# Attention over 100,000 edges: TensorE makes one gathered tile in 16 instead of one in 20

### What is the reference?

```python
def _gatv2(h, src, dst, n, Wl, bl, Wr, br, att, bias):
    H, C = att.shape
    xl = (h @ Wl + bl).reshape(n, H, C)
    xr = (h @ Wr + br).reshape(n, H, C)
    x_i = xl[dst]
    x_j = xr[src]
    e = jax.nn.leaky_relu(x_i + x_j, NEG_SLOPE)
    logit = jnp.einsum('ehc,hc->eh', e, att)
    m = jax.ops.segment_max(logit, dst, num_segments=n)
    ex = jnp.exp(logit - m[dst])
    den = jax.ops.segment_sum(ex, dst, num_segments=n)
    alpha = ex / (den[dst] + 1e-16)
    out = jax.ops.segment_sum(alpha[..., None] * x_j, dst, num_segments=n)
    return out.reshape(n, H * C) + bias
...
for Wl, bl, Wr, br, att, bo, g, be in layers:
    h_new = gelu(_layer_norm(_gatv2(h, src, dst, n, Wl, bl, Wr, br, att, bo), g, be))
    h = h + h_new if h.shape == h_new.shape else h_new
```

### What does the change do?

One tile in 16 is picked (the last of every fourth quad), 50 in an attention instead of 40, so that 750 instead of 760 are gathered. Two instead of four of them are made before the steps. In each of the first 12 blocks the pieces of a fourth tile are compared by VectorE in the last group, and TensorE multiplies them within the softmax of that block into another PSUM bank (`late`, beside `sums`); ScalarE stores that tile after its exponential. The last two blocks are written out on TensorE instead of looped. With the constants of this change `IDLE` is 0.

```diff
-PICK = 5
-PER = 3
-FIRST = 4
+PICK = 4
+PER = 4
+FIRST = 2
 PICKS = QUADS // PICK
 CUTS = ((0, 9), (9, 17), (17, WIN))
 LAST = (PICKS - FIRST) // PER
-assert RING % PICK == 0 and FIRST <= GROUP and PER <= GROUP and E // RROWS == 2 * HALF * P and FIRST + PER * LAST == PICKS and LAST < BLOCKS - 1
+IDLE = GROUP - PER
+assert RING % PICK == 0 and FIRST <= GROUP and IDLE in (0, 1) and E // RROWS == 2 * HALF * P and FIRST + PER * LAST == PICKS and LAST < BLOCKS - 1
...
@@ -689,6 +690,7 @@
         sums = sc.ps("sums", [P, 2, 512])
         turn = sc.ps("turn", [128, 2, 512])
         mixture = turn[0:P, 1, 0:ROW]
+        late = sums[:, 1, 256:256 + ROW]
         wide_srcs = turn[0:P, 0, 0:GROUP * P]
         held_up_too = sc.sem("held_up_too")
...
                 act.wait_ge(srcs_in, landed(m))
                 act.copy(wide_srcs[:, 0:n * P], srcs[:, 0:n * P]).then_inc(laid, 1)
 
-            def store_picked(t):
+            def store_picked(t, bank=mixture):
                 act.wait_ge(mixed, len(CUTS) * (t + 2))
                 if not (isinstance(t, int) and t == 0):
                     act.wait_ge(stored, landed(t - 1, len(PIECES)))
-                act.copy(picked, mixture).then_inc(evicted, 1)
+                act.copy(picked, bank).then_inc(evicted, 1)
                 act.wait_ge(evicted, t + 1)
                 wide(act, store[bass.ds(t, 1), :, :].rearrange("a p f -> (a p) f"), picked, stored)
 
-            def weigh(b):
+            def weigh(b, picking):
                 act.wait_ge(shifted, b + 1)
                 act.activation(weight[:, :, :], weight[:, :, :], ACT.Exp).then_inc(exped, 1)
+                if picking:
+                    store_picked(PER * b + PER - 1 + FIRST, late)
                 act.wait_ge(weights_turned, b + 1)
                 act.activation(fade[:, :], sums[:, 0, 256:256 + HEADS], ACT.Exp).then_inc(faded, 1)
...
@@ -857,21 +867,26 @@
                     ins = pe.matmul(sums[:, p, 0:ACCW], hot32[:, p, j * P:(j + 1) * P], values[:, p, j, :], start=j == 0, stop=j == HALF - 1)
                 ins.then_inc(closed, 1)
 
-            def pick(t, r):
+            def pick(t, r, bank=mixture):
                 pe.wait_ge(noded, len(CUTS) * t + r + 1)
                 if r == 0 and not (isinstance(t, int) and t == 0):
                     pe.wait_ge(evicted, t)
                 for w in range(*CUTS[r]):
-                    ins = pe.matmul(mixture, hot_n[:, w, :], xr[:, w, :], start=w == 0, stop=w == WIN - 1)
+                    ins = pe.matmul(bank, hot_n[:, w, :], xr[:, w, :], start=w == 0, stop=w == WIN - 1)
                 ins.then_inc(mixed, 1)
 
-            def softmax(b, more=True, picked_by=None):
+            def softmax(b, more=True, picked_by=None, late_pick=None):
                 if picked_by is not None:
                     hold(pe, evicted, picked_by, held_up_too)
+                if late_pick is not None:
+                    hold(pe, noded, len(CUTS) * (late_pick + 1), held_up_too)
                 hold(pe, summed, after(BSTEPS * b + BSTEPS - 1), held_up_too)
                 for h in range(HEADS):
                     ins = pe.transpose(turn[0:BT, 0, h * P:(h + 1) * P], logit[:, :, h], g.ident[0:P, 0:P])
                 ins.then_inc(turned, 1)
+                if late_pick is not None:
+                    hold(pe, accd, after(BSTEPS * b - 1), held_up_too)
+                    pick(late_pick, 0, late)
                 hold(pe, ends_ready, b + 1, held_up_too)
                 for k in range(2):
                     ins = pe.transpose(turn[0:HEADS, 1, k * BT:(k + 1) * BT], ends[:, k, :], g.ident[0:BT, 0:BT])
@@ -880,12 +895,17 @@
                 for k in range(2):
                     ins = pe.transpose(turn[0:BT, 1, 2 * BT + k * HEADS:2 * BT + (k + 1) * HEADS], carry_t[:, k, :], g.ident[0:HEADS, 0:HEADS])
                 ins.then_inc(carry_turned, 1)
+                if late_pick is not None:
+                    for r in range(1, len(CUTS)):
+                        pick(late_pick, r, late)
                 places = step_places(nc, pe, g, BSTEPS * b + BSTEPS + 1) if more else None
                 hold(pe, exped, b + 1, held_up_too)
                 for n, t in enumerate((weight, mx)):
                     for h in range(HEADS):
                         pe.transpose(turn[0:P, n, h * BT:(h + 1) * BT], t[:, h, :], g.ident[0:BT, 0:BT])
                 pe.matmul(sums[:, 0, 256:256 + HEADS], slot[:, :], delta[:, :], start=True, stop=True).then_inc(weights_turned, 1)
+                if late_pick is not None:
+                    hold(pe, evicted, late_pick + 1, held_up_too)
                 return places
 
             def four_steps(b, i, places=None, picking=True):
...
@@ -909,28 +929,29 @@
                 places = step_places(nc, pe, g, AHEAD * i + 1)
                 for q in range(AHEAD):
                     if picking and q:
-                        pick(i + FIRST, q - 1)
+                        pick(i - IDLE + FIRST, q - 1)
                     spread_rows(AHEAD * i + q + 1, i + (q + 1) // AHEAD, (q + 1) % AHEAD, places[q])
 
-            with pe.Fori(0, PER) as i:
+            spreads(0, IDLE == 0)
+            with pe.Fori(1, GROUP - 1) as i:
                 spreads(i, True)
-            if PER < GROUP:
-                with pe.Fori(PER, GROUP) as i:
-                    spreads(i, False)
-            def block_of(b, per, picked_by):
-                four_steps(b, 0, softmax(b - 1, picked_by=picked_by), per > 0)
-                if per > 1:
-                    with pe.Fori(1, per) as i:
-                        four_steps(b, i)
-                if per < GROUP:
-                    with pe.Fori(max(per, 1), GROUP) as i:
-                        four_steps(b, i, None, False)
+            spreads(GROUP - 1, False)
+
+            with pe.Fori(1, LAST) as b:
+                four_steps(b, 0, softmax(b - 1, picked_by=PER * b + FIRST - 1, late_pick=PER * b + FIRST - 1), IDLE == 0)
+                with pe.Fori(1, GROUP - 1) as i:
+                    four_steps(b, i)
+                four_steps(b, GROUP - 1, None, False)
                 sum_rows(BSTEPS * b - 1, AHEAD - 1)
-
-            with pe.Fori(1, LAST) as b:
-                block_of(b, PER, PER * b + FIRST)
-            with pe.Fori(LAST, BLOCKS) as b:
-                block_of(b, 0, PICKS)
+            for b in range(LAST, BLOCKS):
+                if b == LAST:
+                    places = softmax(b - 1, picked_by=PICKS - 1, late_pick=PICKS - 1)
+                else:
+                    places = softmax(b - 1, picked_by=PICKS)
+                four_steps(b, 0, places, False)
+                with pe.Fori(1, GROUP) as i:
+                    four_steps(b, i, None, False)
+                sum_rows(BSTEPS * b - 1, AHEAD - 1)
             softmax(BLOCKS - 1, more=False)
             with pe.Fori(0, GROUP) as i:
                 for q in range(AHEAD):
...
@@ -985,7 +1006,7 @@
 
             def choose(b, i, q):
                 if q < len(CUTS):
-                    point(PER * b + i + FIRST, i, q)
+                    point(PER * b + i - IDLE + FIRST, i - IDLE, q)
 
             def weigh(c, i, q, at):
                 dve.wait_ge(closed, after(c, 2))
...
                         elif q > 1 or not first:
                             add_team(c - 2, (q - 2) % AHEAD, pairs[q][1])
 
-            def block_of(b, per):
-                both(b, 0, per > 0)
-                if per > 1:
-                    with dve.Fori(1, per) as i:
-                        both(b, i, True)
-                if per < GROUP:
-                    with dve.Fori(max(per, 1), GROUP) as i:
-                        both(b, i, False)
+            def rest_of(b, picking):
+                with dve.Fori(1, GROUP) as i:
+                    both(b, i, picking)
                 ws = windows_of(nc, dve, g, BSTEPS * b - 2, 2)
                 for q in range(2):
                     add_team(BSTEPS * b - 2 + q, q + 2, ws[q])
                 softmax(b)
 
             with dve.Fori(1, LAST) as b:
-                dve.wait_ge(laid, b + 2)
-                block_of(b, PER)
+                if IDLE == 0:
+                    dve.wait_ge(laid, b + 2)
+                both(b, 0, IDLE == 0)
+                if IDLE:
+                    dve.wait_ge(laid, b + 2)
+                rest_of(b, True)
             with dve.Fori(LAST, BLOCKS) as b:
-                block_of(b, 0)
+                both(b, 0, False)
+                rest_of(b, False)
             last = TEAMS - BSTEPS
 
...
@@ -1957,12 +1975,11 @@
                 sp.dma_start(ew_row[:, :], edge_weight.rearrange("(r l) -> r l", l=rlen)).then_inc(ew_in, 16)
                 wide(sp, x[:, :, :], by_window(nodes), x_in)
                 sp.wait_ge(halved, 1)
-                sp.dma_start(g.picked_src[0:PICKS:2, :], src16[2:RROWS:5, 0, :]).then_inc(kept, 16)
-                sp.dma_start(g.picked_src[1:PICKS:2, :], src16[4:RROWS:5, 1, :]).then_inc(kept, 16)
```

(77 more changed lines are left out.)

### What did one profiled run look like?

The page is one execution under the profiler, slowest core; times in us unless marked ns, Lnnn a source line. Parts: engine busy times, 40 slices in busy tenths (PEclk is TensorE's granted clock), DMA queues, the critical chain, the costliest instruction groups (busy, mean ns, idle before and its releaser), DMA issues. The chain is left out here.

```text
span 6520.3 us, 133948 instructions
## 1 busy us (share of the span) xinstructions
PE 4622.5 (71%) x34231; PEld 4074.0 (62%) x34232; DVE 3864.3 (59%) x9164; ACT 1597.9 (25%) x3365; POOL 3852.1 (59%) x3152
## 2 busy tenths in 40 slices
PE   7868874787888747888887477887763656666665
PEld 5765334677777646777776467777762455555554
DVE  8988126666666566666665766666656433333334
ACT  4764110111111111111111111111111144444443
POOL 0000002778787726887877268878780078888884
PEclk9989986898888878988887788888886778778777
DMA  6863441333333323333333233333331122222221
GB/s 160 221 167 117 121 121 49 80 98 98 98 99 97 96 68 80 98 99 99 99 96 96 68 79 98 99 98 97 93 99 43 47 66 66 65 65 65 66 65 46
DMA packets 633590, 600.24 MB, mean 92 GB/s; under 512 B 244880, under 2 KB 571807, under 8 KB 632685
## 3 DMA queue, kind: packets, MB, share of 16 engines
q0 software_dynamic: 250880, 233.27, 15.7%
q10 hardware_dynamic: 229475, 208.97, 11.0%
q1 hardware_dynamic: 153097, 156.30, 9.0%
HBM read 497.47 MB, written 97.37 MB: 91 GB/s over the span
## 5 line engine op out<-in xcount | busy, mean ns | idle before, releaser
L565 POOL DMA_INDIRECT rows<-row_table,now x2280 | 2829.2, 1241 | 1640.8 <-issue 1527.6
L565 POOL DMA_INDIRECT rows<-node_table,now x800 | 989.9, 1237 | 562.9 <-issue 562.9
L977 DVE SCALAR_TENSOR_TENSOR z<-zp,own 125x512 f32<-125x512 f32 x672 | 464.1, 691 | 832.7 <-PE zp L846 828.1
L857 PEld LDWEIGHTS sums<-both,hot 125*125 125x125 f32 x5376 | 773.9, 201 | 186.9 <-issue 125.8
L857 PE MATMUL sums<-both,hot 125*125 125x137 f32 x5376 | 808.7, 297 | 101.6 <-ACT both L739 73.9
L846 PE MATMUL zp<-rows,ident 125*125 x2700 | 819.2, 430 | 70.2 <-SPq L590 68.9
L865 PE MATMUL turn<-xr,ft 125*125 125x132 f32 x6000 | 785.9, 289 | 70.2 <-DVE ft L946 66.1
L843 PE MATMUL zp<-parts,hot_t 125*125 x8100 | 654.7, 234 | 242.3 <-issue 183.6
L865 PEld LDWEIGHTS turn<-xr,ft 125*125 125x125 f32 x6000 | 760.1, 200 | 76.6 <-DVE ft L946 68.9
L843 PEld LDWEIGHTS zp<-parts,hot_t 125*125 125x125 bf16 x8100 | 614.1, 145 | 278.7 <-issue 276.5
L738 ACT CAST hot<-hot 125x500 f32<-125x500 bf16 x672 | 408.7, 608 | 1479.9 <-PE sums L857 751.1
(11 more groups left out here) (454 smaller groups left out, 5575.7 us busy)
## 6 DMA issues: line engine op xcount, KB each, us to landing
hot<-hots ACTq DMA_DIRECT2D x896, 122.1 KB
hot_t<-hots_t ACTq DMA_DIRECT2D x678, 122.1 KB
counts<-pairs SPq DMA_DIRECT2D x55, 685.1 KB
rows<-row_table,now POOLq DMA_INDIRECT x2280, 3.6
spread_slots<-slot_table POOLq DMA_DIRECT2D x56, 488.3 KB, 5.5
hots_t<-hot_t SPq DMA_DIRECT2D x112, 218.8 KB
hots<-hot_dst SPq DMA_DIRECT2D x112, 218.8 KB
pairs<-cells SPq DMA_DIRECT2D x25, 685.1 KB
```

The lines of the kernel that those rows point to most:

```text
L565: pool.indirect_dma_start(rows[:, q, j, :], None, table, bass.IndirectOffsetOnAxis(ap=now[:, n, lane + j:lane + j + 1], axis=0)).then_inc( ...
L857: ins = pe.matmul(sums[:, p, 0:ACCW], hot32[:, p, j * P:(j + 1) * P], values[:, p, j, :], start=j == 0, stop=j == HALF - 1)
L977: dve.scalar_tensor_tensor(out=z[:, p, :, :], in0=zp[:, p, :, 0:D], scalar=0.0, in1=rows_of(own_att, HALF), op0=ALU.max, op1=ALU.mult).the ...
```

### How long did it take before?

| what | value |
|---|---|
| median of 3 runs | 6526.3 us (6516.55 to 6531.65) |
| the profiled execution: time, span | 6522.08 us, 6520.3 us |
| granted TensorE clock, mean | 0.839 |
| PE, DVE, ACT, POOL busy | 4622.5, 3864.3, 1597.9, 3852.1 us |
| L565 GpSimd gathers of the attentions | x2280, mean 1241 ns, from 1081.8 to 4896.5 us |
| L946 DVE one-hot pieces of the picks | x360, mean 1244 ns |
| L865 PE matmuls of the picks | x6000, mean 289 ns |

### What happened to the run time?

Change in run time: -1.2%.

The kernel after took 6446.1 us, the median of 4 runs (6444.41 to 6455.38), beside 6522.51 us before (6516.55 to 6531.65). The ratio is 0.9883 with a 95% interval of 0.9871 to 0.9895: faster by 1.17%, or 76 us. In a later series the same kernel took 6448.15 us beside 6519.03 us, 71 us less by the medians, with a ratio on record of 0.9883 (0.9868 to 0.9899).

The account below looks back on a forecast made before the run. The prediction took GpSimd's gathers to set the attentions' pace, with the TensorE and VectorE chain nearly as slow. About 72 us saved over three attentions, less some 15 us, gave 6470 us, about 56 us less, range 6440 to 6545 us.

Parts of the forecast that it names:

- Gathers: In each of three attentions, 750 tiles gathered instead of 760, 10 fewer at 1.55 us each: 15.5 us saved.
- The start: Before the first block, two fewer tiles save about 13 us, the fourth pick takes back some 3, leaving about 10.
- The fourth pick's load on VectorE: In steps where VectorE is already busy, its added comparisons (3 x 1.24 us) lengthen the chain by about 2 us.
- The clock: Matmuls in the softmax may keep TensorE's granted clock up, giving a block 3 to 4 us back; held for likelier.
- The 15 us taken off for blocks in which the chain ends last: Some 15 of the 72 us saved are lost in blocks where the TensorE and VectorE chain still ends last.
- The other side: Late pick at low clock makes blocks about 86 us, costs some 65, start returns 30: about 6560 us; slower 0.20.

### Why was the prediction right, and which of its terms were not?

The forecast was 6470 us with a range of 6440 to 6545 us, faster, counted from 6526.3 us; the kernel took 6446.1 us, 76 us less than the 6522.5 us of the kernel before in four runs. That is 6 us inside the lower end of the range. The way and the mechanism were right; the gain was 20 us larger than forecast.

**The main cause.** GpSimd's indirect gathers set the pace of the attentions: 1.24 us busy and 0.30 us of issue for each, 1.55 us in the mean. The change takes away 30 of them, 46.5 us, and shortens GpSimd's three waits at the first softmax from 62.6 to 27.9 us, 34.8 us; its other waits grew by 5.2 us. That is 76.1 us, and the stretches from first to last gather shrank by 76.1 us. Both parts were also tried alone in the kernel before. With 27 gathers left out it took 6467.7 us, 51 us less; GpSimd had 42 us less to do by those gathers and another 16 us by a rewritten loop whose gathers are 7 ns shorter. With one tile in front instead of four and the same 2280 gathers it took 6467.7 us, also 51 us less.

**Gathers, 15.5 us an attention: right.** Three times 15.5 us is what the trace shows.

**The start, 10 us an attention less one gather that falls into the shortened wait, 8.5 us: right, somewhat small.** A tile made before the first step costs VectorE and TensorE, which take turns at it, 6.3 us. In the first attention the time from the first gather to the first softmax fell from 118.8 to 106.3 us, the 12.5 us of two tiles, and the wait at that softmax ended 11.7 us earlier, counted from the first gather, so the fourth pick gave back under 1 us and not 3. The three waits at the first softmax fell by 10.7, 11.4 and 12.6 us, in which the gather that falls into them is already counted: 34.8 us instead of 25 us.

**The fourth pick's load on VectorE, about 2 us a block: wrong in size.** TensorE's four steps in the last group of a block took 10.9 us before and 11.2 us after in the first attention, 0.3 us more. VectorE had the time: its waits for TensorE's logits fell from 828.1 to 646.0 us while its comparisons grew by 112 us (90 x 1.244 us).

**The clock, 3 to 4 us a block given back: wrong in size, and partly misread.** The pick does keep the clock up within the softmax: the granted clock there was 0.61 before and 1.00 after, and eight transposes took 1.91 us at a granted 0.50 and 1.05 us at 1.00, the levels of 1.2 and 2.4 GHz. This agrees with the Trainium skill's page "TensorE: Matmul & The Clock Gate", section "Part 1: The HAM clock gate (the "warmup" mystery)", by which the array runs at half rate unless recent activity has released it. But from the softmax to the second step behind it only 0.3 us was won in one softmax (24.9 to 24.6 us) and 0.8 us in the median of 39 (25.3 to 24.5 us), since the first weighted sum waits there for the other engines, 3.78 us instead of 1.99 us. The forecast also took the 3.85 us of the next pick's first 18 matmuls for the softmax's low clock lasting on. In the trace the clock was back at 1.00 in front of that pick and fell again within it, after TensorE had idled for 1.99 us and worked for about 1 us. That fall stays: in the kernel after, the 8 matmuls of the weighted sum took 2.11 us instead of 1.20 us and the 18 of the pick 2.98 us, and with 50 idle matmuls in each softmax of the kernel before the 18 still took 3.79 us. That kernel took 6517.5 us beside 6519.6 us: no gain that can be measured. The other way, with 22 of the 25 windows of the late pick left out, the kernel after took 6464.9 us, 19 us more, with the low clock back in the softmax; but 10.6 us of that are gathers that were busy for longer, so it doesn't price the clock.

**The 15 us taken off for blocks in which the chain ends last: 5 to 15 us.** GpSimd's waits other than the three first ones grew by 5.2 us in the trace of the first series and by 15.0 us in a second trace of the same kernel, so whether the forecast's 15 us were too much isn't settled. That it stayed small is shown: the chain of TensorE and VectorE runs at 81.8 us a block where it alone is the limit (seen with 27 gathers left out of the kernel after, where TensorE never waited for rows in eleven blocks), and the blocks of the kernel after take 82.4 to 83.0 us, with the fourth pick in them. Beyond that room a saving isn't let through whole: of the 60 us that GpSimd had less to do with those 27 gathers left out, the three attentions gave 33 to 42 us.

Of the 20 us by which the gain was larger than forecast, the start accounts for about 10 us; the rest lies within what these waits differ by from one execution to the next.

**The other side: it would have come true elsewhere.** The forecast saw a slow outcome of about 6560 us if the fourth pick made the chain 86 us a block. With that pick among the steps instead of in the softmax, the blocks with four picks took 86.6 to 88.4 us in the first attention and the kernel 6620.0 us, with the same gathers and the same front. The place of the pick is worth 174 us, more than twice the whole gain.

### What carries over to other kernels?

Where one engine sets the pace and another stands just behind it, look for stretches in which the second waits for others before moving work to it; here 50 matmuls in a softmax cost nothing that can be measured, and among the steps they made the kernel 174 us slower. To find how much more can be moved, leave out some of the pace-setting work until the second engine no longer waits for it, and read the block time there (81.8 us here). Check in that trace that the remaining work of the pace-setter kept its duration, which it didn't here (8 ns a gather). Work ahead of a pipeline counts as soon as its filled ring makes the pace-setter wait: the kernel after with one tile less in front and one gather more an attention took 6414.1 us, 34 us less, 11 us of them by shorter gathers and most of the rest by shorter waits.

### What did the runs show of the hardware that was not expected?

The busy time of an indirect gather isn't constant. Its median is 1209 ns in eight of the eleven traces and 1201 ns in the three kernels whose GpSimd loop is written in two parts. The mean over an attention lay between 1231 and 1251 ns, through some 10% of gathers of 1.3 to 1.7 us. Over 2250 gathers 7 ns are 16 us, a fifth of the change measured here.

The long gathers follow a VectorE instruction. In the kernel before, 180 of the 225 that took over 1.29 us start while the multiplication of L992 runs, which takes 0.69 us and has both inputs and its output in SBUF, and every one of the 180 ends 1.08 us after that multiplication ends (1077 to 1094 ns). The same holds in the kernel after (its L1013: 179 of 239, 1077 to 1092 ns). Two neighbouring gathers of the timeline of the kernel before, with VectorE's instructions beside them:

```profile
1358.33 1.21 POOL L565 DMA_INDIRECT rows<-row_table,now  x1 [0.30 <-SPq L577]
...
1359.75 0.68 DVE L992 TENSOR_TENSOR both<-rows,xl 125x512 f32<-125x512 f32 x1
...
1359.84 1.67 POOL L565 DMA_INDIRECT rows<-row_table,now  x1 [0.30 <-issue]
...
1361.15 0.16 DVE L984 TENSOR_TENSOR both<-both,zp 125x16 f32<-125x16 f32 x1
```

The multiplication ends at 1360.43 us, the long gather at 1361.51 us. The short addition of L984 overlaps long gathers as often (53 of 58 between 1225 and 2175 us, and 179 of all 612), but it comes right behind and doesn't fix their end. So a gather that starts under the multiplication looks held up until that ends. A gather that starts up to 34 ns behind the multiplication's start isn't lengthened (42 of 42 in the kernel before); of the 181 that start later than that, with over 0.215 us of it still to run, 180 are. No run takes the multiplication away, so that it is the cause isn't shown by an experiment. What all long gathers of the kernel before take beyond 1.209 us adds up to 72 us, as much as the whole change saved.
